# The front of a two-layer interaction kernel rearranged: tables, spreads, one-hots, picks, and the low parts of the second filter

### Which function is being tuned?

```python
e = stack([tbl_f[ids[:, f]] for f in range(32)], axis=1)         # (1024, 32 fields, 32)
def layer(x0, prev, W):                                            # N = 128 outputs
    z = einsum('bhd,bmd->bhmd', x0, prev).reshape(b, h * m, d)
    return relu(einsum('bpd,pn->bnd', z, W[0]))
c1 = layer(e, e, filter_0)                                         # filter_0: (1, 32*32, 128)
c2 = layer(e, c1, filter_1)                                        # filter_1: (1, 32*128, 128)
h = concat([concat([c1, c2], 1).sum(-1), dense_ctx], 1)            # (1024, 272)
h = relu(h @ W_top1 + b_top1); h = relu(h @ W_top2 + b_top2); y = h @ W_top3
```

### What was edited?

- One load of filter 0 in place of two; it no longer shares memory with z. Filter 1 comes as one half and two quarters, and the quarters are issued once the eleventh gather has landed.
- Five banks for the spreads, four of which go ahead of the first look-up; one warming matmul in place of three at the start.
- A chunk of one-hots is made whole by one engine: chunks 0, 2, 4 by VectorE, 1, 3 by ScalarE, which loads its function table first.
- Picks go over two banks at once, so 14 instructions of double width in place of 28; ScalarE copies a part of the doubled rows.
- All low parts of filter 1 are made on GpSimd, each quarter in two instructions, the last three after the first half product; two of the high parts move behind the copies ahead.
- The first low y goes ahead of products 2 and 3, `turn_x(0)` behind the first bank, the turns of the rest from bank 1 to bank 2.

```diff
-LOWS_BY_DVE = 2
-WARM_FIRST, WARM = 3, 2
+ONE_HOT_BY_ACT = (1, 3)
+PICKS = ((0, 1), (2, 3), (4, 5))
+SPREADS_AT = {0: (0, 1, 2, 3), 1: (4,)}
+W1_LOADS = ((0, 2), (2, 3), (3, 4))
+LOW_PIECES = 2
+WARM_FIRST, WARM = 1, 2
-REST_TURNS_AT = {1: (0, 1, 2), 3: (3, 4)}
+REST_TURNS_AT = {2: (0, 1, 2), 3: (3, 4)}
...
-        ps_spread = (ps_d[2], ps_0)
+        ps_spread = (ps_d[2], ps_0, ps_a[3], ps_d[0], ps_d[1])
+        ps_pair = (ps_a_all[:, 0:2, :], ps_a_all[:, 2:4, :], ps_d_all[:, 0:2, :])
...
-            for k in range(4):
+            sp.dma_start(w0_both[:, :, :, :], f0[:, :, :, :]).then_inc(w0_loaded, NDMA)
+            for k, (first, end) in enumerate(W1_LOADS):
+                if k == 1:
+                    held = len(GATHER_ENDS) - 3
+                    sp.wait_ge(gathered[held], NDMA * (GATHER_ENDS[held] - GATHER_ENDS[held - 1]))
...
-            for k in range(LOWS_BY_DVE, 4):
+            for k in range(4):
+                if k == 1:
+                    pool.wait_ge(z0_made, HALF_MADE[0])
                 low_filter_1(k)
...
+            act.wait_ge(ones_made, 1)
+            nc.scalar.activation(act_ready[:, :], one[:, :], ACT.Abs)
             act.wait_ge(iota_made, 1)
+            for n, k in enumerate(ONE_HOT_BY_ACT):
+                one_hot_chunk(n, k)
+            high_filter_1(0)
+            high_filter_1(1)
+            act.wait_ge(rows_picked, len(PICKS) - 1)
+            nc.scalar.activation(rows[:, F * D:F * D + by_act], rows[:, 0:by_act], ACT.Copy).then_inc(doubled_by_act, 1)
             copy_ahead(0, 1)
             copy_ahead(U0 - 1, U0 - 1)
+            high_filter_1(2)
             copy_x(0, 1)
             ahead_high_y0()
-            copy_x(1, 0)
+            high_filter_1(3)
...
             diag(0)
             diag(1)
-            one_hot_low(0)
-            for k in range(2, SPREADS):
-                diag(k)
-                one_hot_low(k - 1)
-            one_hot_low(SPREADS - 1)
+            diag(2)
+            diag(3)
+            one_hot_chunk(0)
+            diag(4)
+            one_hot_chunk(2)
...
-            for k in range(LOWS_BY_DVE):
-                low_filter_1(k)
...
             full_product(0)
             half_product()
+            copy_ahead()
             full_product(1)
-            copy_ahead()
+            dve.wait_ge(yh0_ahead, 1)
+            low_y0(0, slice(0, P), yl0_ahead)
             full_product(2)
             full_product(3)
-            dve.wait_ge(yh0_ahead, 1)
-            low_y0(0, slice(0, P), yl0_ahead)
             half_products()
...
-            warm(WARM)
-            for k in range(len(GATHER_ENDS) - 1):
+            warm(WARM, ps_0)
+            for k in range(len(GATHER_ENDS) - 2):
                 pe.wait_ge(gathered[k], NDMA * (GATHER_ENDS[k] - (GATHER_ENDS[k - 1] if k else LOOKUPS)))
-                warm(1)
-            pe.wait_ge(rows_picked, len(batch))
+                warm(1, ps_0)
+            pe.wait_ge(rows_picked, len(PICKS) - 1)
+            warm(1, ps_0)
+            pe.wait_ge(rows_picked, len(PICKS))
+            warm(1, ps_0)
```

More of the change, by code:

```diff
@@ L122, in batches, with build @@
     return found
-def build(nc, dense, ids, small_tables, sizes, tables, w_top1, w_dense, w_top2, small, f0_hm, f0_mh, filter_1, out):
+def build(nc, dense, ids, small_tables, sizes, tables, w_top1, w_dense, w_top2, small, f0, filter_1, out):
     batch = batches(sizes)
@@ L150, in build @@
         z = sb("z", [P, U0, COLS])
-        w0 = sb("w0", [P, U0, N])
+        w0_both = sb("w0_both", [P, 2, U0, N])
+        w0 = w0_both[:, 0, :, :]
         folded_sum = sb("folded_sum", [P, HB, N])
@@ L183, in build @@
         one = sb("one", [P, 1])
+        act_ready = sb("act_ready", [P, 1])
         picked = sb("picked", [P, span_at[-1]], I32)
@@ L196, in build @@
         far_z = looked[:, 0:F * P].rearrange("p (h b) -> p h b", b=P)
-        ps_a = [ps(f"ps_a{p}", [P, COLS]) for p in range(A_RING)]
-        ps_d = [ps(f"ps_d{p}", [P, COLS]) for p in range(D_RING)]
+        ps_a_all = ps("ps_a", [P, A_RING, COLS])
+        ps_d_all = ps("ps_d", [P, D_RING, COLS])
+        ps_a = [ps_a_all[:, p, :] for p in range(A_RING)]
+        ps_d = [ps_d_all[:, p, :] for p in range(D_RING)]
         ps_0 = ps("ps_0", [P, COLS])
@@ L203, in build @@
         one_hot = pools[:, :, 0:LOOKUPS, :]
-        ps_spread = (ps_d[2], ps_0)
+        ps_spread = (ps_d[2], ps_0, ps_a[3], ps_d[0], ps_d[1])
         ps_look = (*ps_a, *ps_d)[:len(batch)]
+        ps_pair = (ps_a_all[:, 0:2, :], ps_a_all[:, 2:4, :], ps_d_all[:, 0:2, :])
         ps_turn = (ps_d[1], ps_d[2])
         ps_ahead = (ps_a[0], ps_a[1], ps_a[2])
-        ps_rest_z = (ps_d[2], ps_a[3], ps_d[1], ps_a[3], ps_d[2])
-        ps_warm = ps_0
+        REST_BANK = (("d", 2), ("a", 3), ("d", 1), ("a", 3), ("d", 2))
+        ps_rest_z = [{"a": ps_a, "d": ps_d}[ring][p] for ring, p in REST_BANK]
         d_last = banks_before("D", QS, 0)
@@ L220, in build @@
         rows_doubled = sem("rows_doubled")
+        doubled_by_act = sem("doubled_by_act")
         table_loaded = [sem(f"table_loaded{k}") for k in range(len(LOOK_LOADS))]
@@ L276, in build @@
         w0_loaded = sem("w0_loaded")
-        w1_loaded = [sem(f"w1_loaded{k}") for k in range(4)]
+        w1_loaded = [sem(f"w1_loaded{k}") for k in range(len(W1_LOADS))]
         mlp_loaded = sem("mlp_loaded")
@@ L292, in build @@
         MLP_LOADS = 5
-        W0_LOADS = 2
         def rows_of_slice(j):
@@ L314, in build @@
         HALF_MADE = (2, 6)
+        by_act = batch[PICKS[-1][0]][0] * D
         def rest_copied_by(j):
@@ L349, in _ @@
                 sp.dma_start(looked[:, cols], small_tables[:, cols]).then_inc(table_loaded[k], NDMA)
-            sp.dma_start(w0[:, :, :], f0_hm[:, :, :]).then_inc(w0_loaded, NDMA)
-            sp.dma_start(w0_swap, f0_mh[:, :, :]).then_inc(w0_loaded, NDMA)
-            for k in range(4):
-                hs = slice(k * F // 4, (k + 1) * F // 4)
-                sp.dma_start(w1_raw[:, k * W1_PART:(k + 1) * W1_PART].rearrange("p (h n) -> p h n", n=N),
+            sp.dma_start(w0_both[:, :, :, :], f0[:, :, :, :]).then_inc(w0_loaded, NDMA)
[3 more added lines that the diff above has]
+                    sp.wait_ge(gathered[held], NDMA * (GATHER_ENDS[held] - GATHER_ENDS[held - 1]))
+                hs = slice(first * F // 4, end * F // 4)
+                sp.dma_start(w1_raw[:, hs.start * N:hs.stop * N].rearrange("p (h n) -> p h n", n=N),
                              filter_1[:, hs, :]).then_inc(w1_loaded[k], NDMA)
@@ L403, in low_filter_1 @@
             def low_filter_1(k):
-                cols = slice(k * W1_PART, (k + 1) * W1_PART)
+                n = W1_PART // LOW_PIECES
                 pool.wait_ge(wh1_made, k + 1)
-                nc.gpsimd.tensor_tensor(wl1[:, cols], w1_raw[:, cols], wh1[:, cols].bitcast(F32),
-                                        ALU.subtract).then_inc(w1_ready[k], 1)
+                for at in range(k * W1_PART, (k + 1) * W1_PART, n):
+                    nc.gpsimd.tensor_tensor(wl1[:, at:at + n], w1_raw[:, at:at + n], wh1[:, at:at + n].bitcast(F32),
+                                            ALU.subtract).then_inc(w1_ready[k], 1)
             def pair(q, e):
@@ L486, in take_bank, with one_hot_chunk @@
                 ins.then_inc(act_taken, 1)
-            def one_hot_high(k):
+            def one_hot_chunk(n, k):
                 fs = slice(SPREAD * k, min(SPREAD * k + SPREAD, LOOKUPS))
[L491 to L496, removed]
+                act.wait_ge(id_spread, k + 1)
+                for c in range(2):
+                    nc.scalar.activation(one_hot[:, c, fs, :],
+                                         ps_spread[k][:, 0:(fs.stop - fs.start) * P].rearrange("p (f b) -> p f b", b=P),
+                                         ACT.Abs, bias=row_of[:, c:c + 1], scale=-1.0).then_inc(distance_made, 1)
+                for c in range(2):
+                    to = one_hot[:, c, fs, :]
+                    act.wait_ge(distance_made, 2 * n + c + 1)
+                    nc.scalar.activation(to, to, ACT.Relu, bias=one[:, 0:1], scale=-1.0).then_inc(one_hot_by_act, 1)
             def copy_ahead(first, last):
@@ L527, in rest_high_y0, with high_filter_1 @@
                 nc.scalar.activation(yh[0][:, P:], ps_0[:, P:], ACT.Relu).then_inc(yh_made, 1)
+            def high_filter_1(k):
+                cols = slice(k * W1_PART, (k + 1) * W1_PART)
+                load = [k < end for _, end in W1_LOADS].index(True)
+                act.wait_ge(w1_loaded[load], NDMA)
+                nc.scalar.activation(wh1[:, cols], w1_raw[:, cols], ACT.Copy).then_inc(wh1_made, 1)
             def copy_x(n, k):
@@ L556, in _ @@
                         if q == 0 and e == 0:
+                            if k == 0:
+                                copy_x(1, 0)
                             for j in REST_BY_ACT.get(k, ()):
@@ L659, in copy_rest @@
```

(67 more changed lines are left out.)

1 line of the change is left out of this document (removed).

### What did one profiled run look like?

One profiled execution on the slowest core, in us unless ns is written; L12 is line 12 of the kernel. 1 busy time (PEld: TensorE's weight loads), 2 busy tenths in 40 slices (PEclk: granted clock), 3 DMA queues, 4 the chain that ended last, 5 costly groups with the idle time before them and its releaser, 6 DMA issues.

```text
span 275.7 us, 3736 instructions; the slowest of 8 cores (267.3 to 275.7 us)
## 1 busy us (share of the span) xinstructions
PE 255.8 (93%) x1070; PEld 192.0 (70%) x1070; DVE 235.0 (85%) x430; ACT 186.1 (67%) x656; POOL 189.0 (69%) x120
## 2 busy tenths in 40 slices
PE   7468949999999999999999999999999999999977
PEld 3467538686776687768776876687668776888965
DVE  3316993497899999999999999999999999999981
ACT  0526215596796599659966996699669966999401
POOL 5860600099589678967996799679967996898930
PEclk9777977999999999999999999999999999999997
DMA  6993004878000493039304300420000000000000
GB/s 159 300 272 123 1 0 122 283 246 238 18 0 0 110 286 124 0 87 286 143 1 95 114 4 0 124 86 2 0 0 1 0 4 0 1 0 0 2 0 1
DMA packets 8758, 22.28 MB, mean 81 GB/s; under 512 B 1489, under 2 KB 1746, under 8 KB 8482
## 3 DMA queue, kind: packets, MB, share of 16 engines
q1 hardware_dynamic: 8320, 21.84, 26.8%
q0 software_dynamic: 416, 0.21, 0.5%
q10 hardware_dynamic: 2, 0.00, 0.0%
HBM read 21.25 MB, written 0.80 MB: 80 GB/s over the span
## 4 chain that ended last, share of the span: by engine, by line
DVE 47%; PE 33%; issue 19%; ACT 0%; POOL 0%; DVEq 0%; POOLq 0%
DVE parts L600 15%; DVE y L612 11%; PE ps_a L930 9%; PE ps_d L930 8%; DVE z L677 7%; DVE parts L590 5%; PE ps L879 4%; PE ps_a L969 3%; DVE rows L731 2%; PE ps L936 2%; DVE acc L700 1%; PE ps L897 1%; PE ps_d L1044 1%; DVE w L769 1%; PE ps L888 1%
## 5 line engine op out<-in xcount | busy, mean ns | idle before, releaser
L484 ACT ACTIVATE pools<-ps_a,rows 128x128 f32<-128x128 f32 x620 | 166.5, 440 | 39.9 <-PE ps_a L930 39.6
L416 POOL TENSOR_TENSOR paired_sum<-pools 128x1024 f32<-128x1024 f32 x31 | 74.8, 2414 | 54.9 <-ACT pools L484 54.9
L600 DVE SCALAR_TENSOR_TENSOR parts<-ps_d,rows,parts 128x128 f32<-128x128 f32 x248 | 68.2, 340 | 7.6 <-PE ps_d L930 7.4
L612 DVE TENSOR_REDUCE y<-parts 128x128 f32<-128x1024 f32 x31 | 62.1, 2002 | 0.0
L930 PE MATMUL ps_a<-wh,yh 128*128 128x512 f32 x155 | 60.4, 389 | 0.0
L930 PE MATMUL ps_a<-wl,yh 128*128 128x512 f32 x155 | 59.5, 408 | 0.0
L930 PE MATMUL ps_a<-wh,yl 128*128 128x512 f32 x155 | 56.2, 394 | 0.0
L425 POOL TENSOR_TENSOR folded_sum<-paired_sum 128x512 f32<-128x512 f32 x31 | 47.9, 1546 | 2.4
L435 POOL TENSOR_TENSOR parts<-folded_sum,pools 128x512 f32<-128x512 f32 x31 | 45.9, 1480 | 2.4
L677 DVE TENSOR_TENSOR z<-xs,xp 128x1024 f32<-128x1024 f32 (+1 forms) x21 | 44.7, 2130 | 0.0
L930 PE MATMUL ps_d<-wl,yh 128*128 128x512 f32 x93 | 39.2, 421 | 0.0
(11 more groups left out here) (98 smaller groups left out, 194.5 us busy)
## 6 DMA issues: line engine op xcount, KB each, us to landing
xs<-x_dram SPq DMA_DIRECT2D x28, 256.0 KB, 4.7
parts<-in_filter SPq DMA_DIRECT2D x4, 512.0 KB
w_plain<-in_filter SPq DMA_DIRECT2D x1, 2048.0 KB, 12.0
looked<-x_last SPq DMA_DIRECT2D x1, 2048.0 KB, 12.5
looked<-in_small_tables SPq DMA_DIRECT2D x2, 960.0 KB
xp<-x_dram SPq DMA_DIRECT2D x7, 256.0 KB, 3.4
w<-in_w_top SPq DMA_DIRECT2D x2, 512.0 KB, 6.0
looked<-in_small_tables SPq DMA_DIRECT2D x1, 896.0 KB, 6.5
```

What stands on the lines that cost most here:

```text
L416: nc.gpsimd.tensor_tensor(paired_sum[:, :, :], pools[:, e % 2, 0:n, :], pools[:, e % 2, n:2 * n, :], ALU.add).then_inc(paired, 1)
L484: ins = nc.scalar.activation(pools[:, e % 2, HB * a + i, :], ps_a[number % A_RING][:, i * N:(i + 1) * N], ACT.Copy, scale=rows[:, x:x + 1])
L600: ins = nc.vector.scalar_tensor_tensor(out=parts[:, e, i, :], in0=bank[:, i * N:(i + 1) * N], scalar=rows[:, x:x + 1], in1=parts[:, e, i, ...
L612: nc.vector.tensor_reduce(y1[:, e, :], parts[:, e, 0:PART_UNITS, :].rearrange("p u n -> p n u"), AX.X, ALU.add).then_inc(reduced, 1)
```

### How fast was the old version?

| | |
|---|---|
| time, median of 3 (lowest to highest) | 279.31 us (278.17 to 279.48) |
| the profiled execution's own time | 277.7 us |
| span of its slowest core (core 3) | 275.7 us; all cores 267.3 to 275.7 |
| TensorE busy in the span | 255.8 us (93%) |
| VectorE, ScalarE, GpSimd busy | 235.0 us (85%), 186.1 (67%), 189.0 (69%) |
| mean granted TensorE clock, core 3 | 0.963 |

### What was predicted before the run?

TensorE is almost never idle from the second layer's first pass on, so only an earlier start of that pass pays: 279.3 - 13.1 (earlier pass) + 1.5 (GpSimd's low parts) = 267.7 us, range 264 to 273.5.

### Faster or slower?

Faster: a run takes 3.3% less time than it did.

| | before | changed |
|---|---|---|
| time, median of 5 | 279.48 us | 271.3 us |
| ratio to before, 95% interval | | 0.9674 (0.959 to 0.9758) |
| the profiled execution's own time | 277.7 us | 269.2 us |
| span of its slowest core | 275.7 us, core 3 | 267.1 us, core 7 |
| spans of cores 0 to 3 | 272.6 to 275.7 us | 260.4 to 262.5 us |

One of the five executions took 292.1 us, with four cores at a mean granted clock of 0.83 to 0.84; the ratio leaves it out, and two more in which one die was over 1% longer than the other at a lower clock.

The account below looks back on a forecast made before the run.

Parts of the forecast that it names:

- The first product, forecast at 25.6: Start of the first product: look-ups end near 23.4, then 1.9 us for five double-width picks and 0.3 for the doubling.
- look-ups back to back from about 9.5, end near 23.4: Look-ups without waits: 3.75 us for the first 16, 2.8 for 12, 0.5 for a spread, 6.8 for the last 48.
- a wait of 7.81 us on VectorE: Kernel before, look-ups: VectorE stood idle 7.81 us ahead of a one-hot, counted among the look-ups' waiting for one-hots.
- The way behind the look-ups, forecast at 2.2 us: Last look-up to first product: five double-width picks at 375 ns, 1.9 us, and 0.3 for the doubling; low parts leave VectorE.
- From the product to the pass, forecast at 5.2 us: First product to first second-layer pass: 6.25 us before, less one turn of 1.08 that moves behind the pass.
- The 1.5 us for GpSimd's subtractions beside the products: Charge of 1.5 us: with GpSimd making low parts beside them, products 1 to 3 get slower and remaining turns come late.
- Holding the filter's last half for the gathers: Gathers land by the first product, as half the filter no longer goes ahead of them; no separate size given.
- the pass was forecast 13.1 us sooner: First 128x512 pass of the second layer: starts near 30.9 us instead of 44.0.

### Why the time was forecast right, and which steps were not

**The forecast and the cause.** I forecast 267.7 us with a range of 264 to 273.5; 271.3 was measured. The idea, that the kernel is full from its first second-layer pass on and pays only by letting that pass start sooner, held: between the slowest cores the pass moved from 44.01 to 36.09 us, 7.9 of the 8.6 us by which the span shrank. The main cause is the shorter way from the last look-up to the first product, 2.36 us in place of 8.22. The picks and the filter sum took 5.52 us of it (29.54 to 35.06) and now take 2.01 (27.39 to 29.40), and two low parts of the filter, 2.35 us, are no longer made there. The second cause is that the look-ups start at 8.44 us in place of 10.83. From their start to their end they took no less on these cores, 18.95 us against 18.71.

With only the spreads and one-hots put back as before (two banks in turn, each chunk made half by one engine and half by the other, three warming matmuls first) the kernel took 274.96 us, 3.7 more. Its look-ups then ended where the latest core of the kernel before had them (31.60 against 31.49 us, both on core 1), and the first product followed 2.53 us later in place of 6.56. The time was still 0.9856 of before (0.9765 to 0.9948). So both parts are real: the one-hots and the shorter way behind the look-ups. Within the second, the double-width picks and the earlier filter sum were not undone one by one; their shares are read from the traces.

**The first product, forecast at 25.6, came at 29.75.** The step that failed is "look-ups back to back from about 9.5, end near 23.4". They began at 8.44 and ended at 27.39 on the slowest core, 4.0 us late; on cores 0 to 3 they ended at 19.9 to 21.0, sooner than forecast. I took only semaphores as reasons to wait. While gathers (the indirect DMAs that GpSimd issues for the large tables) are under way, the instructions of TensorE on one die come up to 2.2 us apart with no wait among them, and after it the clock is at its lower level. Holding back the loads of both filters did not change that, a later start only moved it, and with the gathers behind the look-ups it was gone on all eight cores, with the last look-up at 19.0 to 20.5 us.

The same mistake stands in my reading of the kernel before, where I took the idle time of the look-ups for waiting for one-hots. On the other die the same program had its last look-up done at 21.7 to 24.5 us, 5 us or more before the 29.54 of core 3, so much of that idle time was this delay. I read a wait of 7.81 us on VectorE ahead of its one-hot chunk at 17.56 as part of it; the chunk's spread had ended at 15.01, so 2.5 us of it had no such reason. The next chunk began at 22.09, 4.6 us after its spread had ended (17.51), and the trace named the releaser "remote". The change did not remove the delay.

**The way behind the look-ups, forecast at 2.2 us, took 2.36.** One copy of double width took 395 to 400 ns, where I had said 375.

**From the product to the pass, forecast at 5.2 us, were 6.34.** I had taken the 6.25 us of before and subtracted 1.08 for the earlier of two turns (transposes on TensorE), which moves behind the pass. (25.6 and 5.2 give 30.8, where I wrote 30.9.) That term was wrong: moving the turn gave next to nothing. Core 0 of the kernel before had its clock in full from the turns to the pass:

```profile
38.11 0.74 PE L853 MATMUL ps_a<-ident,xs 128*128 128x128 f32 x5 [2.60 <-DVE xs L640]
...
40.56 0.71 PE L872 MATMUL ps_d<-ident,rows 128*128 128x128 f32 x4
...
41.03 0.47 PE L930 MATMUL ps_a<-wl,yh 128*128 128x512 f32 x1
```

The turn (L872) still stood ahead of the pass there, and the stretch took 2.92 us; the changed kernel took 2.86. The turn had filled the time in which ScalarE and VectorE made the first y. Two things that I left out nearly cancel. TensorE's seven warming matmuls, whose results nobody reads and which are there to keep its clock up, no longer fit into its waiting time: they ran from 27.23 to 33.40, and the turns, ready at 30.73, began at 33.23, 2.5 us late. In return the clock was full, so that turns to pass took 2.86 us and not the 5.29 of core 3 before (38.72 to 44.01), where the granted clock (third from the end in this window) was at half:

```profile
38.70:44.00 5.30, 5.28 (x23) 4.82 (x24) 3.00 (x7) 1.53 (x4) 0.00 (x0) 0.50 0.20 69
```

With five of the seven warming matmuls left out the pass came 3.8 us after the product, clock still full on the slow cores. The block also hid one of the change's own gains: with two quarters of the low parts back on VectorE, ahead of the first product, the kernel took 270.19 us, which is no slower.

**The 1.5 us for GpSimd's subtractions beside the products were not paid.** The mechanism is there: two products took 2.82 us in place of 1.56. But TensorE had banks to work on and stood idle for only 0.25 us waiting for them, and from the first pass to the end were 231.0 us against 231.7. The Trainium skill, in SBUF — State Buffer, section "SBUF: two separate sides", states that VectorE and GpSimd share one pair of ports as an exclusive lock, which an instruction holds to its end; a VectorE instruction with two inputs in SBUF wants it against a GpSimd one that reads SBUF. The traces agree: the filter sum took 2.59 us while GpSimd subtracted and ended 0.68 us after GpSimd's 4.67 us did (33.03), and 0.82 us when GpSimd stood still.

**Holding the filter's last half for the gathers** I had counted as what lets them land in time. On the slowest core nothing waited for it: without the hold the kernel took 271.56 us, the same, and only the cores of the faster die waited longer, 1.7 to 3.1 us in place of 0.4 to 1.5.

The terms that missed add up: the pass was forecast 13.1 us sooner and came 7.9 us sooner, 4.1 of the difference up to the first product, nearly all of it by the look-ups, and 1.1 behind it; 1.5 came back from the charge that was not paid, and 0.7 more, which leaves 8.6 us of the 11.6 forecast (8.2 by the medians). That misses of 5.2 us were met by 2.2 us the other way is luck, and it helped the forecast to stay inside its range.

### What carries over to other kernels?

A wait that is shortened on one engine shows what stood behind it: fillers such as warming matmuls are sized to the wait of the kernel before, and have to be cut when the wait goes, or they become the path. Look at both dies before you explain an idle time: here the same program was 5 us or more quicker through its look-ups on one die, which no reason inside the program explains. And compare dies in the same condition: cores 0 to 3 became 12 us shorter and cores 4 to 7 only 3.5, but the disturbed die was the first before and the second after, and like with like they gained 7.2 and 8.2 us. Where instructions of one bank stand apart with no wait in the program, look at what another engine is doing at that time, and test it by moving that work, not by reading bandwidths.

### What did the runs show of the hardware?

- With indirect gathers issued by GpSimd every 1.2 us, single TensorE instructions of one die came 0.7 to 2.7 us apart, most often near 0.73, 1.46 or 2.19 us, for up to 8 us. The gathers were issued from 3 us on; the gaps stood mostly between 14 and 22 us. It struck the four cores of one die, in six of the profiled runs: cores 4 to 7 in three of them and cores 0 to 3 in the other three, also with 11 GB/s of traffic. In the kernel before, and with the one-hots made as before, it showed on VectorE instead, on cores 0 to 3, where a chunk began up to 5.4 us after both its spread and VectorE were ready. GpSimd's own issue went on evenly at 1.21 us. Why only one die, and by what way the gathers reach TensorE's instructions, stays open; no run told it.
- The Trainium skill, in Runtime: NRT & Kernel Launch, section "Instruction fetch mechanics", states that each engine's instructions are brought in by DMA in blocks of 16 KiB. The traces show such packets (0.02 MB on an instruction queue, on core 7 of the changed kernel one near 27 us), but none inside the slow stretch of that core, so that they are tied to it is not shown.
- On core 7 of the changed kernel TensorE worked 1.46 us of the 4 from 16 to 20 us; the clock granted was 0.83 there and 0.50 from 20 to 24, the lower of its two levels (1.2 and not 2.4 GHz). In another run, with fewer warming matmuls, core 0 fell to the lower level after an idle time of 1.91 us that followed only four warming passes.
